# Third attention: softmax denominators spread by a constant product and inverted in 512 columns

## What was changed

The heads tile is multiplied by a constant 128x128 matrix that has a one where the row is the first row of the column's slot: one product over 512 columns gives every row of a slot its denominator. VectorE inverts the 128x512 result in four parts of 128 columns, one after each row maximum of the step after "sums", and multiplies the heads by it. The aside "scale", GpSimd's spread and both sets of transposes go; the projections of the first three sequences run three steps earlier than before, in the steps that "scale" had.

```diff
@@ -1650,7 +1650,7 @@
         pen, open_, closed, lost = sb("pen", [P, S]), sb("open", [P, S]), sb("closed", [P, S]), sb("lost", [P, S])
         missing = sb("missing", [P, PAIRS])
         junk = sb("junk", [P, 4, S])
-        over, over_wide = sb("over", [P, 2, QT_B * 4]), sb("over_wide", [P, 2, QT_B * 4, SLOT])
+        first_rows, over = sb("first_rows", [P, P]), sb("over", [P, S])
         WkR, bqR, dots = sb("WkR", [P, GROUPS, HID]), sb("bqR", [P, GROUPS, HID]), sb("dots", [P, GROUPS, HID])
         q_bias = sb("q_bias", [P, GROUPS])
 
@@ -1667,7 +1667,7 @@
 
         s = {k: c.sem("a2_" + k) for k in ("w_in", "fold_in", "zeroed", "prep_made", "prep", "q_made", "q_out",
                                            "fold_made", "fold_out", "folded", "nat", "max", "turned_made", "exped",
-                                           "attended", "heads_out", "misc_made", "misc_done", "spread", "penned",
+                                           "attended", "heads_out", "misc_made", "misc_done", "inverted", "penned",
                                            "rows", "gone", "rows_ready")}
         k_in, v_in, rows_in = ([c.sem(f"a2_{n}{i}") for i in range(2)] for n in ("k_in", "v_in", "rows_in"))
 
@@ -1684,7 +1684,7 @@
         def loads(sp):
             for dst, src in ((WqT, w["WqT"]), (WkS, w["Wk_slots"]), (WkR[:, :, :], w["Wk_rows"]),
                              (bqR[:, :, :], w["bq_rows"]), (blocks, consts["slot_blocks"]),
-                             (raw_cols[:, :], mask_cols)):
+                             (raw_cols[:, :], mask_cols), (first_rows[:, :], consts["first_rows"])):
                 sp.dma_start(dst, src).then_inc(s["w_in"], 16)
             load_rows(sp, 0)
             load_keys(sp, 0)
@@ -1733,10 +1733,9 @@
         for p in range(PAIRS):
             misc[4 * p + 4] = ("turn", p)
             misc[4 * p + 13] = ("sums", p)
-            misc[4 * p + 15] = ("scale", p)
         for b in range(B):
             for t in range(QT_B):
-                misc[16 * b + 30 + 4 * t if b < B - 1 else 16 * b + 28 + t] = ("project", QT_B * b + t)
+                misc[16 * b + 27 + 4 * t if b < B - 1 else 16 * b + 28 + t] = ("project", QT_B * b + t)
         end_step = max(misc) + 1
         order = {use: n for n, use in enumerate(misc[k] for k in sorted(misc))}
         width = lambda kt: S - kt * P
@@ -1833,15 +1832,8 @@
                                               neg_max[:, p % 2, t, :, :].rearrange("p h e -> p (h e)"), c.ident[:, :])
                     elif kind == "sums":
                         pe.wait_ge(s["heads_out"], p + 1)
-                        for t in range(QT_B):
-                            mm = pe.transpose(PS[:, BANK_MISC, t * P:(t + 1) * P],
-                                              heads[:, b % 2, g, t * P:(t + 1) * P], c.ident[:, :])
-                    elif kind == "scale":
-                        pe.wait_ge(s["spread"], p + 1)
-                        for t in range(QT_B):
-                            mm = pe.transpose(PS[:, BANK_MISC, t * P:(t + 1) * P],
-                                              over_wide[:, p % 2, 4 * t:4 * t + 4, :].rearrange("p h e -> p (h e)"),
-                                              c.ident[:, :])
+                        mm = pe.matmul(PS[:, BANK_MISC, :], first_rows[:, :], heads[:, b % 2, g, :], start=True,
+                                       stop=True)
                     else:
                         if p == 0:
                             pe.wait_ge(s["folded"], 1)
@@ -1851,7 +1843,7 @@
                                            start=(g == 0), stop=(g == GROUPS - 1))
                     mm.then_inc(s["misc_made"], 1)
 
-                pe.wait_ge(s["w_in"], 96)
+                pe.wait_ge(s["w_in"], 112)
                 for g in range(GROUPS):
                     k = g // 2
                     mm = pe.matmul(PS[:, BANK_MISC, g * P:(g + 1) * P], WqT[:, k * P:(k + 1) * P],
@@ -1896,7 +1888,14 @@
                     dve.tensor_tensor_scan(lost[:, :], closed[:, :], closed[:, :], 1.0, ALU.mult, ALU.mult)\
                        .then_inc(s["gone"], 1)
 
-                def row_max(u):
+                def invert(p, part):
+                    n, cols = order["sums", p], slice(part * P, (part + 1) * P)
+                    dve.wait_ge(s["misc_made"], n + 1)
+                    if p >= 1:
+                        dve.wait_ge(s["misc_done"], order["sums", p - 1] + 1)
+                    dve.reciprocal(over[:, cols], PS[:, BANK_MISC, cols]).then_inc(s["inverted"], 1)
+
+                def row_max(u, between=None):
                     p, qt = divmod(u, 4)
                     b, g = divmod(p, 4)
                     if u % 16 == 0:
@@ -1912,6 +1911,8 @@
                         dve.tensor_tensor_reduce(junk[:, i % 4, 0:n], PS[:, i % RING_A, 0:n], masks[:, b % 2, qt, 0:n],
                                                  -1.0, 3e38, ALU.add, ALU.min, neg_max[:, p % 2, qt, j, 0:1])\
                             .then_inc(s["max"], 1)
+                        if between:
+                            between(j)
 
                 def evacuate(p):
                     b, g = divmod(p, 4)
@@ -1931,16 +1932,13 @@
                         q = QS[:, g, b * S:(b + 1) * S]
                         dve.tensor_tensor(q, q, bank, ALU.add).then_inc(s["misc_done"], 1)
                     elif kind == "sums":
-                        dve.reciprocal(over[:, p % 2, :], bank.rearrange("p (n e) -> p n e", e=SLOT)[:, :, 0])\
-                           .then_inc(s["misc_done"], 1)
-                    elif kind == "scale":
                         h = heads[:, b % 2, g, :]
-                        dve.wait_ge(s["heads_out"], p + 1)
-                        dve.tensor_tensor(h, h, bank, ALU.mult).then_inc(s["misc_done"], 1)
+                        dve.wait_ge(s["inverted"], 4 * p + 4)
+                        dve.tensor_tensor(h, h, over[:, :], ALU.mult).then_inc(s["misc_done"], 1)
                     else:
                         add_scaled(dve, c, 2, c.X[:, p, :], bank[:, 0:D]).then_inc(s["misc_done"], 1)
 
-                dve.wait_ge(s["w_in"], 96)
+                dve.wait_ge(s["w_in"], 112)
                 dve.tensor_tensor(dots[:, :, :], WkR[:, :, :], bqR[:, :, :], ALU.mult).then_inc(s["prep"], 1)
                 dve.tensor_scalar(pen_cols[:, :], raw_cols[:, :], -1.0, NEG, ALU.add, ALU.mult).then_inc(s["prep"], 1)
                 dve.wait_ge(s["prep"], 1)
@@ -1950,15 +1948,21 @@
                    .then_inc(s["prep"], 1)
                 for step in range(end_step):
                     u = step - LEAD
+                    summed = (step - 14) // 4 if step % 4 == 2 and 14 <= step < 14 + 4 * PAIRS else None
                     if step < UNITS:
                         if step % 16 == 2:
                             batch_missing(step // 16)
-                        row_max(step)
+                        row_max(step, (lambda part: invert(summed, part)) if summed is not None else None)
                         if step % 16 == 8:
                             batch_lost(step // 16)
                     if u - AV_LAG >= 0 and (u - AV_LAG) % 4 == 3 and (u - AV_LAG) // 4 < PAIRS:
                         evacuate((u - AV_LAG) // 4)
-                    if step in misc:
+                    if summed is not None:
+                        if step >= UNITS:
+                            for part in range(4):
+                                invert(summed, part)
+                        aside("sums", summed)
+                    if step in misc and misc[step][0] != "sums":
                         aside(*misc[step])
                     if step == 6:
                         dve.wait_ge(s["fold_out"], 2)
@@ -1989,13 +1993,9 @@
 
             @block.gpsimd
             def _(pool):
-                for p in range(PAIRS):
-                    pool.wait_ge(s["misc_done"], order["sums", p] + 1)
-                    pool.tensor_copy(over_wide[:, p % 2, :, :],
-                                     over[:, p % 2, :].unsqueeze(2).to_broadcast([P, QT_B * 4, SLOT]))\
-                        .then_inc(s["spread"], 1)
-                    if p % 4 == 0 and p // 4 + 1 < B:
-                        batch_rows(pool, p // 4 + 1)
+                for b in range(1, B):
+                    pool.wait_ge(s["misc_done"], order["sums", 4 * (b - 1)] + 1)
+                    batch_rows(pool, b)
 
 
 
@@ -3276,6 +3276,7 @@
     group = np.arange(4)
     given["const_slot_blocks"] = ((P * (group[None, :, None] // 2) + p[:, None, None]) // DH
                                   == 4 * group[None, :, None] + p[None, None, :] // SLOT).astype(np.float32)
+    given["const_first_rows"] = (p[:, None] == SLOT * (p[None, :] // SLOT)).astype(np.float32)
     given["const_pad_counts"] = np.where(p < WINDOW - 1, np.minimum(p + 1, WINDOW - 1 - p), 0)[:, None]\
         .astype(np.float32)
     given["const_later"] = (p[None, :] > p[:, None]).astype(np.float32)
```

## The computation

```python
p = softmax(q @ k.T, causal and key mask)   # 512 x 512 for each of 64 heads
heads = p @ v
x = x + tanh(g) * (concat(heads) @ Wo + bo)
```

## Baseline

| | before |
|---|---|
| time, median of 3 | 2248.9 us |
| profiled execution: time | 2266.18 us |
| profiled execution: span | 2264.4 us |
| TensorE matmul busy | 1780.3 us, 79% |
| VectorE busy | 947.8 us, 42% |
| ScalarE busy | 494.6 us, 22% |
| GpSimd busy | 309.3 us, 14% |
| mean granted TensorE clock | 0.853 |

### One profiled run, no edit

One profiled execution on the slowest core, in us unless ns is written; L12 is line 12 of the kernel. 1 busy time (PEld: TensorE's weight loads), 2 busy tenths in 40 slices (PEclk: granted clock), 3 DMA queues, 4 the chain that ended last, 5 costly groups with the idle time before them and its releaser, 6 DMA issues. The chain is left out here.

```text
span 2264.4 us, 28468 instructions
## 1 busy us (share of the span) xinstructions
PE 1780.3 (79%) x9439; PEld 1077.5 (48%) x9440; DVE 947.8 (42%) x3703; ACT 494.6 (22%) x997; POOL 309.3 (14%) x254
## 2 busy tenths in 40 slices
PE   7888798992887938986999996402999299997598
PEld 4355554551334635554444443401666155665265
DVE  4998232223311151555356663681233413663500
ACT  2111520110211012331244442100111032332210
POOL 2775320002000000002011100002000410000000
PEclk7899699996876968898589999555999697999799
DMA  8200620113000000003101101206333300000001
GB/s 222 68 1 1 210 86 17 40 41 121 19 0 0 1 34 0 1 1 81 49 1 43 39 1 53 99 13 216 102 116 109 119 1 1 2 2 10 29 0 37
DMA packets 72319, 112.51 MB, mean 50 GB/s; under 512 B 7685, under 2 KB 52709, under 8 KB 70213
## 3 DMA queue, kind: packets, MB, share of 16 engines
q1 hardware_dynamic: 57854, 82.87, 11.4%
q10 hardware_dynamic: 10246, 16.55, 2.2%
q0 software_dynamic: 4096, 11.54, 1.6%
HBM read 92.44 MB, written 18.50 MB: 49 GB/s over the span
## 5 line engine op out<-in xcount | busy, mean ns | idle before, releaser
L187 DVE SCALAR_TENSOR_TENSOR resid<-PS,tanh_gates,resid 128x256 f32<-128x256 f32 x96 | 46.2, 483 | 271.3 <-PE PS L2401 119.7
L1912 DVE CUSTOM_DVE_ANT_0 a_junk<-PS,a_masks 128x128 f32<-128x128 f32 (+3 forms) x256 | 115.6, 488 | 104.4 <-PE PS L1788 102.0
L1987 ACT ACTIVATE a_PT<-PS,a_pen_cols 128x512 f32<-128x512 f32 (+3 forms) x256 | 120.8, 523 | 145.9 <-PE PS L1805 145.9
L1788 PE MATMUL PS<-a_KS,a_QS 32*128 32x512 f32 (+3 forms) x512 | 136.7, 524 | 13.8 <-DVE a_neg_max L1912 11.7
L615 DVE CUSTOM_DVE_ANT_0 a_products<-PS,a_near 128x128 f32<-128x128 f32 x512 | 110.5, 285 | 7.3 <-PE PS L794 7.1
L1802 PE MATMUL PS<-a_QS,a_KS 32*128 32x128 f32 (+3 forms) x512 | 110.7, 509 | 0.0
L2229 DVE CUSTOM_DVE_ANT_0 a_junk<-PS,a_masks 128x144 f32<-128x144 f32 x256 | 68.8, 304 | 64.7 <-PE PS L2135 63.9
L1788 PEld LDWEIGHTS PS<-a_KS,a_QS 32*128 32x128 f32 x512 | 58.4, 199 | 73.6 <-DVE a_neg_max L1912 51.4
L2757 POOL DMA_INDIRECT f_c_got<-expert_out,f_place x32 | 31.4, 980 | 416.7 <-PEq L2753 407.6
L2135 PE MATMUL PS<-a_KS,a_QS 32*128 32x144 f32 x512 | 83.6, 357 | 3.5 <-DVE a_neg_max L2229 2.6
L2658 PE MATMUL PS<-f_W,f_e_hidT 128*128 x368 | 83.3, 379 | 0.9 <-DVE f_e_hidT L2723 0.9
(11 more groups left out here) (469 smaller groups left out, 3703.5 us busy)
## 6 DMA issues: line engine op xcount, KB each, us to landing
f_e_brow<-in_L_ffn_b_dram SPq DMA_DIRECT2D x23, 512.0 KB, 4.3
f_e_xr<-expert_in SPq DMA_DIRECT2D x46, 128.0 KB, 2.2
expert_out<-f_e_y SPq DMA_DIRECT2D x46, 128.0 KB, 1.7
f_Wg<-in_L_ffn_gate_w_dram SPq DMA_DIRECT2D x2, 2048.0 KB, 15.3
f_Wu<-in_L_ffn_up_w_dram SPq DMA_DIRECT2D x2, 2048.0 KB, 21.1
f_Wd<-in_L_ffn_down_w_dram SPq DMA_DIRECT2D x4, 1024.0 KB, 13.6
a_KS<-in_ctx_key_slots_dram SPq DMA_DIRECT2D x4, 1024.0 KB, 6.7
a_VS<-in_ctx_value_slots_dram SPq DMA_DIRECT2D x4, 1024.0 KB, 10.5
```

What stands on the lines that cost most here:

```text
L1788: pe.matmul(PS[:, i % RING_A, 0:n], QS[r, g, b * S + qt * P:b * S + (qt + 1) * P], KS[r, b % 2, g, 0:n], start=True, stop=True).then_inc(s ...
L1912: dve.tensor_tensor_reduce(junk[:, i % 4, 0:n], PS[:, i % RING_A, 0:n], masks[:, b % 2, qt, 0:n], -1.0, 3e38, ALU.add, ALU.min, neg_max[:, ...
L1987: act.activation(PT[:, u % PT_RING, j, 0:width(kt)], PS[:, BANK_B + j, 0:width(kt)], ACT.Exp, bias=bias).then_inc(s["exped"], 1)
```

## On the chip

Slower: a run takes 3.1% more time than it did.

The changed kernel took 2318.82 us (median of 4 runs, 2316.12 to 2327.49) against 2248.34 us for the kernel before beside it: a ratio of 1.0311 with a 95% interval of 1.0257 to 1.0366, or about 70 us more. The profiled executions have spans of 2325.7 and 2264.4 us.

The account below looks back on a forecast made before the run. TensorE was taken to set the pace in the third attention, held up by VectorE's work between row maxima; 32 + 4.5 + 2 - 3 = +35 us from 2249 gave 2284 us, between 2264 and 2304 us.

Parts of the forecast that it names:

- TensorE's work would stay equal: Per pair, one constant product over 512 columns, about 0.9 us, replaces eight 128x128 transposes that took about the same in all.
- The 3 us credited for the round saved: One round through the side bank saved per pair, estimated at 0.2 us, 3 us in all, subtracted from the sum.
- The price of a 128-column reciprocal: On VectorE, 950 ns each from the slope of 6.2 ns a column; four take 3.8 us a pair.
- The stall of 2.1 us a pair: TensorE held up in the 384-column unit: about 2.1 us in each of 15 pairs, 32 us.
- 6.7 us for VectorE: VectorE's need in the 384-column unit: 4 x 0.55 for maxima, 3.8 for reciprocals, 0.7 for the product with the heads.
- 3.4 for TensorE: TensorE's time in the 384-column unit, about 3.4 us, from 1219.22 to the projection at 1222.63.
- 1.2 taken up by the lead of the two score banks and the next unit: Of the 3.3 us excess in the 384-column unit, an estimated 1.2 us is absorbed, leaving about 2.1 us of stall.
- 2 in the tail: In the tail, where nothing overlaps the inversions, an estimated 2 us is added.
- The extra 4.5 us at the starts of sequences: At three batch starts VectorE also sums missing keys in the 384-column unit: another 1.5 us each, 4.5 in the sum.
- The step that failed: the clock: If TensorE's stalls brought its clock down, the kernel would take over 2300 us; no separate chance given.

## Looking back

### Why the prediction was right in direction and too small

A pair (one sequence, four heads) is worked in four units, of 128, 256, 384 and 512 columns of scores.

The main cause of the measured outcome: VectorE's four reciprocals of 128 columns, 944 ns each, lie between the row maxima of the 384-column unit, in which TensorE has only 4.0 us of work. VectorE needs 5.9 us there. TensorE's weight loads wait three times for 0.7 to 0.9 us, behind two of the reciprocals and the multiplication that follows them, where with copies these waits were 0.2 us or none, and then its granted clock falls from 2.4 to 1.2 GHz for most of the next unit, to which the change also moved the projection. With the reciprocals replaced by copies of the same columns, and nothing else changed, the kernel took 2250.9 us, 0.9985 times the kernel before (0.9946 to 1.0024); with the reciprocals 2318.8.

Where the 68 us between those two lie, by their traces: the 12 pairs between units 15 and 63 (of 64, counted from 0) took 255.5 against 198.0 us. At full clock the 384-column unit took 6.02 instead of 4.01 us, so 12 x 2.0 = 24 us are plain stall. The other 33 us lie in the units of 512, 128 and 256 columns and go with the clock, which stood at 1.2 GHz for 104.6 us of the stretch against 10.2. The tail took 51.9 instead of 42.2 us.

Point by point:

- That TensorE's work would stay equal, eight transposes against one product of 512 columns: right. The version with copies has the product, the moved projections and none of the transposes, and its time can't be told from the kernel before. (The two sums were not as equal as written: by the projection's eight passes of 256 columns in 1.95 us, two of 512 make 0.98 us, and the eight transposes 2 x 0.61 = 1.22.) The 3 us credited for the round saved are less than that comparison can tell, so they are neither shown nor refuted.
- The price of a 128-column reciprocal, forecast as 950 ns from the slope between 16 and 32 columns: right, 944 ns. A copy of the same columns took 286 ns. The Trainium skill, page "VectorE: DVE Perf Modes", section "First, the fixed hardware budget", says that the reciprocal is a divide that iterates with a repeat count of 8. The trace agrees in that it is the slow operation, though at 944 against 286 ns it is not eight times a copy.
- The stall of 2.1 us a pair: right in size, 2.0 us, but by luck. It was made of 6.7 us for VectorE, 3.4 for TensorE and 1.2 taken up by the lead of the two score banks and the next unit. Measured were 5.9 us (a reciprocal and the next maximum together take 1.29 us, so a maximum adds 0.34, not 0.55), 4.0 us, and nothing taken up. It was also counted for 15 pairs with one in the tail. The first inversions come at step 14 and there are scores up to step 63, so 13 pairs have them between maxima and three have them in the open: 26 instead of 32 us there, and 10 us instead of 2 in the tail. The extra 4.5 us at the starts of sequences were not there: the 384-column unit of the three first pairs took 6.02, 6.02 and 6.45 us, against 6.02 in the others, and the unit before it, in which VectorE takes that sum, 5.15 us against 5.55 before the change. So without the clock the terms come to 26 + 10 = 36 us, where the forecast had 35: the misses cancelled.
- The step that failed: the clock. The prediction named it ("if TensorE's stalls brought its clock down it would be over 2300 us") but gave it no term in the sum and kept it out of the range, without a reason. It was the largest term, 33 us. The trace of before, where the clock was at 1.00 through nearly all pairs, did not show how near it was to falling in the others. But it had a sign, and a price: there, too, the clock fell after VectorE's sum over the missing keys had stalled TensorE (a unit of 5.55 us instead of 3.14) at the start of three sequences, and the 384-column unit then took 4.97 us instead of 4.00 once and 7.06 and 7.07 instead of 5.50.
- The projection was left out of the account. In the kernel before it lay in the 384-column unit and covered most of such a stall: with four idle reciprocals added there, and the projection where it was, the unit grew by only 0.7 us (5.51 to 6.22), the clock stayed up, and the kernel took 17 us more. The change moved it into the next unit. The same reciprocals in a unit without a projection, the 256-column one, cost 39 us. But the projection alone does not explain that the clock stayed up: in three early pairs, which have none, the 384-column unit with the idle reciprocals grew from 4.00 us or less to 5.20 and the clock stayed at 1.00 as well. That kernel does not have the multiplication of the heads in this unit, so VectorE needs 5.2 us there and not 5.9.

That the gaps are what brings the clock down is shown from two sides. When two score products were repeated in front of the waits, the 512-column unit of most pairs took some 5 us at full clock (in a pair of the third sequence 5.04 us instead of 7.89 at 0.57). The time of the kernel did not fall (2321.9 us), since the repeats cost 0.6 us a pair, the stall of the inversions remained, and in the three pairs that begin a sequence, where the wait lies ahead of the repeats, the clock fell as it does without the repeats, and the 384- and 512-column units together took 10 us more in all. With two inversions and two copies the gaps were shorter, the clock held in most pairs (34.1 us at 1.2 GHz), and about a third of the loss was left (34% by the times, 32% by the 12 pairs). The Trainium skill, page "TensorE: Matmul & The Clock Gate", section "A second HAM failure mode: psum-queue depth-cycling", describes this shape, frequent short pauses between groups of matmuls that make the clock swing between its two levels. The trace agrees, with waits of 0.41, 0.71, 0.91 and 0.85 us ahead of the fall. By that page a fall of the clock was a case to price. With the 33 us measured for it the forecast would have been 2317 us, by the other misses cancelling.

What stays open: the changed kernel with the projection in the same unit as the inversions was not tried (there it would wait for the multiplication that follows them), nor was a version with the multiplication in the next unit, nor a real one with one inversion in each unit. No run says which of the gaps is the one that matters. The length of a single one does not decide it: with one idle reciprocal in each unit, a wait of 1.64 us left the clock at 1.00.

### What to carry to other kernels

When VectorE work is put between two steps that TensorE waits for, compare both engines' work in that one unit, not their shares over 30 us: 5.9 us against 4.0 stalled TensorE, while 5.7 us against 5.5 cost 0.7. Where a sum shows several TensorE waits of 0.7 us and more close together, work out the next unit at the lower clock too and give that case a chance. With three such waits more the clock fell in 11 of 12 pairs; with the four idle reciprocals in the 256-column unit it fell in 4 of the 10 pairs that do not begin a sequence; in the kernel before, with one or two such waits a pair, it fell in none of those ten. And look whether independent TensorE work (here a projection) can be kept in the same unit. A reciprocal is worth doing on few columns: 16 cost 254 ns, four times 128 cost 3.8 us of VectorE, while the eight transposes that the small one needs cost TensorE 1.2 us (twice 0.61).

### What was not expected of the hardware

The clock fell with no wait of the weight loads longer than 0.91 us in the pair of the third sequence that was read in detail, and with the matmuls listed as busy 5.85 of 6.02 us in the unit before the fall, while one wait of 1.64 us elsewhere did not bring it down. Matmul busy time gave no warning. The waits of the weight loads on the row maxima are a weak one: 76.8 us after against 51.4 before, but 58.2 with copies, which lost nothing, and 61.8 with the repeated products, which lost as much. The score products' weight loads, before and after:

```profile
L1788 PEld LDWEIGHTS PS<-a_KS,a_QS 32*128 32x128 f32 x512 | 58.4, 199 | 73.6 <-DVE a_neg_max L1912 51.4
...
L1787 PEld LDWEIGHTS PS<-a_KS,a_QS 32*128 32x128 f32 x512 | 65.3, 222 | 106.2 <-DVE a_neg_max L1911 76.8
```

And where the clock fell all the same, the repeated products cost more: the 384-column unit of the first pair of the last sequence took 9.46 us at clock 0.63, where without them it took 6.45 us at 0.60, while a pair in which the clock held paid 0.62 us in that unit.
